# Weights packed on the host and loaded a stage ahead, with one barrier per stage instead of two

## What was changed

- The host writes the weights of each stage into one array of 128 rows (two more for the mix's large matrices), already turned where the kernel needs that, with the vectors behind them as columns, or repeated on all rows.
- Two shared areas of SBUF, `lane_a` and `lane_b`, take the packs in turn: each stage's SyncE stream issues the load of the next stage's pack. The identity, the constant -0.5 and the parity columns are also shared and set once. The first stage's pack is issued ahead of the input. The bfloat16 cast of the causal attention's weights runs at the end of the decay attention.
- The float8 rounding of the last stage's weight, twelve operations of VectorE, is spread over three sequences of the biased attention.
- `HEAD` and the second barrier of a stage are gone; semaphores start from zero.
- In the experts stage GpSimd computes the first three inverse roots before its set-up; in the mix it issues the first gathers before its set-up, ScalarE halves two weights in place, and GpSimd drains explicitly after its last gather of a stage.

```diff
     def block(self):
         self.nc.all_engine_barrier()
-        for sem in self.sems:
-            if sem not in self.no_head:
-                self.nc.sync.sem_inc(sem, HEAD)
-        self.nc.all_engine_barrier()
         return self.ctx.enter_context(self.nc.Block())
+class Shared:
+    def __init__(self, nc, ctx):
...
+        self.ident = sb("ident", [P, P])
+        self.minus_half = sb("minus_half", [P, 2, TB])
+        self.parity = sb("parity", [P, 2])
+        self.a = sb("lane_a", [P, LANE_A])
+        self.b = sb("lane_b", [P, LANE_B])
...
+        self.wt_ffn = sb("wt_ffn", [P, DC, D], BF16)
 def decay_attention
+            sp.dma_start(pack[:, :], ins["pack_dec"]).then_inc(loaded, 16)
             for q in range(4):
                 sp.dma_start(X[:, 8 * q:8 * q + 8, :], x_v[:, 8 * q:8 * q + 8, :]).then_inc(x_in[q], 16)
-            sp.dma_start(w_nat[:, :, :], ins["L0_attn_o_w"]...).then_inc(loaded, 16)
-            with nc.allow_non_contiguous_dma(reason="vectors of 256 numbers"):
...
+            sp.dma_start(sh.a[:, 0:LANE_A - 1], ins["pack_xa"]).then_inc(sh.sems["xa_in"], 16)
...
+            act.wait_ge(sh.sems["xa_in"], 16)
+            act.activation(sh.w_xa, sh.a[:, 0:4 * DC * D]..., ACT.Copy).then_inc(sh.sems["xa_cast"], 1)
 def experts_ffn
+            sp.dma_start(sh.b[:, :], ins["pack_mix"]).then_inc(sh.sems["mix_in"], 16)
...
                     pool.indirect_dma_start(gx[:, j % RING, t, :], None, tokens, ...)
+            pool.drain()
             for i in range(2):
                 pool.wait_ge(kept[i], ...)
 def time_channel_mix, sync
-            for n, m in enumerate(("att_Wk", "att_Wv", "att_Wr", "att_Wo", "ffn_Wr")):
-                sp.dma_start(w_nat[:, n, :, :], ...).then_inc(s_["loaded"], 16)
...
+            sp.dma_start(fk[:, :, :], ins["pack_fk"]...).then_inc(s_["loaded_fk"], 16)
+            sp.dma_start(fv[:, :, :], ins["pack_fv"]...).then_inc(s_["loaded_fv"], 16)
+            sp.dma_start(sh.a[:, :], ins["pack_xb"]).then_inc(sh.sems["xb_in"], 16)
 tensor
-            pe.wait_ge(s_["loaded"], 16 * n_loads)
-            transpose_blocks(pe, blocks, banks, ident[:, :], s_["turned"], s_["freed"])
-            pe.wait_ge(s_["freed"], n_blocks + HEAD)
+            pe.wait_ge(sh.sems["mix_in"], 16)
 scalar, ahead of its loop
+            act.activation(w[:, 3, :, :], w[:, 3, :, :], ACT.Copy, scale=0.5).then_inc(s_["wo_ready"], 1)
             read_input(1)
+            act.wait_ge(s_["loaded_fv"], 16)
+            for g2 in range(HC // 2):
+                act.activation(fv[:, 2 * g2:2 * g2 + 2, :], fv[:, 2 * g2:2 * g2 + 2, :], ACT.Copy, scale=0.5).then_inc(s_["fv_ready"], 1)
 def biased_attention, vector (weigh(n) is the n-th of the twelve steps of quantise_weight)
+                    if b in (1, 2, 3):
+                        weigh(STEPS * (b - 1) + g)
                 chain.close()
+            dve.wait_ge(s_["weighed"], 12)
 def float8_ffn, vector
             measure(2, 0)
             measure(3, 1)
-            quantise_weight()
```

More of the change, by code:

```diff
@@ L66, in make_identity @@
     pool.memset(ident, 0.0).then_inc(sem, 1)
-    pool.wait_ge(sem, 1 + HEAD)
+    pool.wait_ge(sem, 1)
     pool.affine_select(out=ident, in_=ident, compare_op=ALU.not_equal, fill=1.0, base=0,
                        pattern=[[-1, P]], channel_multiplier=1).then_inc(sem, 1)
[L72 to L89, removed]
 def layer_norm_stats(dve, chain, src, stats, aggr, measured):
@@ L228, in decay_attention @@
         p_m = [ph.ps(f"p_m{i}") for i in range(2)]
-        loaded = ph.own("loaded")
-        x_in = [ph.own(f"loaded_x{q}") for q in range(4)]
+        loaded = ph.sem("loaded")
+        x_in = [ph.sem(f"loaded_x{q}") for q in range(4)]
         ident_ready, groups_ready = ph.sem("ident_ready"), ph.sem("groups_ready")
-        turned, freed = ph.sem("turned"), ph.sem("freed")
         qk_ready, coef_sum, consts = ph.sem("qk_ready"), ph.sem("coef_sum"), ph.sem("consts")
@@ L291, in _ @@
         def _(pe):
[L292 to L300, removed]
+            pe.wait_ge(ident_ready, 2)
+            pe.wait_ge(groups_ready, 5)
+            pe.wait_ge(qk_ready, 1)
             pe.matmul(p_t[1][:, 0:DC], groups[:, :], qk[:, :], start=True, stop=True).then_inc(coef_sum, 1)
-            pe.wait_ge(wt_ready, DC + HEAD)
-            pe.wait_ge(consts, 1 + HEAD)
+            pe.wait_ge(wt_ready, DC)
+            pe.wait_ge(consts, 1)
             def turn_input(n, s):
-                pe.wait_ge(normed, n + 1 + HEAD)
+                pe.wait_ge(normed, n + 1)
                 if not first(n):
-                    pe.wait_ge(v_ready, n + HEAD)
+                    pe.wait_ge(v_ready, n)
                 for c in range(DC):
@@ L430, in _ @@
                 chain.close()
-            dve.wait_ge(added, B + HEAD)
+            dve.wait_ge(added, B)
 PAIRS = H // 2
@@ L504, in causal_attention @@
         p_o = ph.ps("p_o")
-        names = ("loaded_w loaded_c ident_ready w_ready consts cast ones_set measured var_eps rstd_ready normed turned_c turned_x "
+        names = ("ident_set consts cast ones_set measured var_eps rstd_ready normed turned_c turned_x "
                  "c_ready x_ready k_proj q_proj v_proj k_read q_read v_read k_ready q_ready v_ready off_ready neg_ready scored shifted exped p_turned p_copied_a p_copied_v "
                  "pv sums_read sums_turned o_ready turned_o oT_ready y_ready y_read y_biased added chain_v chain_p stood_v stood_p").split()
-        s_ = {n: ph.own(n) if n.startswith(OWN) else ph.sem(n) for n in names}
-        ctx_in = [ph.own(f"ctx_in{s}") for s in range(2)]
-        raw_in = [ph.own(f"raw_in{s}") for s in range(2)]
+        s_ = {n: ph.sem(n) for n in names}
+        ctx_in = [ph.sem(f"ctx_in{s}") for s in range(2)]
+        raw_in = [ph.sem(f"raw_in{s}") for s in range(2)]
         block = ph.block()
@@ L553, in _ @@
             load(0, 0, 0)
[L554 to L560, removed]
+            sp.wait_ge(s_["consts"], 1)
+            sp.dma_start(sh.a[:, 0:E * D + E * (HC + DC)], ins["pack_moe"]).then_inc(sh.sems["moe_in"], 16)
             for b, h, s in turns(sp):
@@ L1087, in biased_attention @@
         p_o = ph.ps("p_o")
-        names = ("loaded_w loaded_c ident_ready turned freed consts ones_set measured var_eps rstd_ready normed turned_c turned_x "
+        names = ("weighed consts ones_set measured var_eps rstd_ready normed turned_c turned_x "
                  "c_ready x_ready k_proj q_proj v_proj k_ready q_ready v_ready neg_ready scored shifted exped p_turned p_copied_a p_copied_v "
                  "pv sums_read sums_turned o_ready turned_o oT_ready y_ready y_biased added chain_v chain_p stood_v stood_p").split()
-        s_ = {n: ph.own(n) if n.startswith(OWN) else ph.sem(n) for n in names}
-        ctx_in = [ph.own(f"ctx_in{s}") for s in range(2)]
-        raw_in = [ph.own(f"raw_in{s}") for s in range(2)]
+        s_ = {n: ph.sem(n) for n in names}
+        ctx_in = [ph.sem(f"ctx_in{s}") for s in range(2)]
+        raw_in = [ph.sem(f"raw_in{s}") for s in range(2)]
         block = ph.block()
@@ L1292, in turn_sums @@
                 last.then_inc(s_["sums_turned"], 1)
-            pe.wait_ge(s_["ident_ready"], 2 + HEAD)
-            pe.wait_ge(s_["ones_set"], 1 + HEAD)
-            pe.wait_ge(s_["loaded_w"], 64)
-            blocks = [w_nat[:, n, ot, ct * P:(ct + 1) * P] for n in range(4) for ct in range(DC) for ot in range(DC)]
-            transpose_blocks(pe, blocks, p_s, ident[:, :], s_["turned"], s_["freed"])
-            pe.wait_ge(s_["freed"], 4 + HEAD)
-            pe.wait_ge(s_["consts"], 1 + HEAD)
+            pe.wait_ge(sh.sems["xb_in"], 16)
+            pe.wait_ge(s_["consts"], 1)
             turn_context(0, 0, 0)
@@ L1661, in experts_ffn @@
         p_y = ph.ps("p_y")
-        names = ("loaded ident_ready set_up turned freed measured var_eps rstd_ready normed turned_x xT_ready logits lg_read "
+        names = ("set_up measured var_eps rstd_ready normed turned_x xT_ready logits lg_read "
                  "gap_ready exp_ready both_ready counted owned hot hot_read source_ready gT_turned gT_ready hidden gelu_ready y_ready gy_ready "
                  "chain_v chain_p stood_p").split()
-        s_ = {n: ph.own(n) if n.startswith(OWN) else ph.sem(n) for n in names}
-        stored_x = [ph.own(f"stored_x{i}") for i in range(2)]
-        fed = [ph.own(f"loaded_w{i}") for i in range(RING)]
-        drawn = [ph.own(f"loaded_gx{i}") for i in range(RING)]
+        s_ = {n: ph.sem(n) for n in names}
+        stored_x = [ph.sem(f"stored_x{i}") for i in range(2)]
+        fed = [ph.sem(f"loaded_w{i}") for i in range(RING)]
+        drawn = [ph.sem(f"loaded_gx{i}") for i in range(RING)]
         kept = [ph.sem(f"kept{i}") for i in range(2)]
@@ L1718, in _ @@
         def _(pool):
-            make_identity(pool, ident[:, :], s_["ident_ready"])
+            for b in range(3):
+                wait_alone(pool, s_["stood_p"], (s_["measured"], b + 1))
```

(41 more changed lines are left out.)

871 lines of the change are left out of this document (410 added, 461 removed).

## What the kernel has to compute

```python
x = x + decay_attention(ln(x))               # scan over time per head, RMS norm, one 256x256 projection
x = x + causal_attention(ln(x), ctx)         # 16 heads, bfloat16 rounding, 4 weights of 256x256
x = x + experts_ffn(ln(x))                   # 8 experts 256->1024->256, the best 2 of each token
x = x + time_channel_mix(ln(x))              # WKV scan, then a squared-relu FFN 256->1024->256
x = x + biased_attention(ln(x), ctx, bias)   # 16 heads, 4 weights of 256x256
x = x + float8_ffn(ln(x))                    # input and weight rounded to float8 e4m3, 256->256
```

## Baseline

| what | value |
| --- | --- |
| time of the kernel, median of 3 | 2101.44 us (2100.91 to 2102.62) |
| the profiled execution: its own time, its span | 2094.1 us, 2092.3 us |
| busy share of the span: TensorE, VectorE, ScalarE, GpSimd | 82%, 60%, 54%, 27% |
| mean granted TensorE clock | 0.924 of full speed |
| gap dec to xa, 110 to 125 us: TensorE busy | 4.69 of 15 us, clock 0.50 (0.50 to 130, then 0.99, then 1.00) |
| in it, 115 to 120 us: ScalarE busy | 1.70 us (the cast of xa's weights among it) |
| gap xa to moe, 445 to 455 us: TensorE busy | 0 us, clock 0.50, and 0.50 from there to 480 |
| gap moe to mix: last moe operation ends, first load of mix is issued | 1066.4 us, 1078.71 us |
| mix: GpSimd issues its first eight gathers | 1080.88 to 1091.4 us |
| mix: TensorE and ScalarE turn and evacuate 13 banks of weights | 1097.05 to 1106.7 us |
| gap xb to ffn, 2020 to 2025 us: TensorE busy | 0 us |

### Its profile

How to read it: one execution, slowest core, us unless ns; L and a number is a source line. 1 busy time by engine, 2 the same in 40 slices (tenths; PEclk the granted TensorE clock), 3 DMA queues, 4 the chain that set the end, 5 groups by cost and what they waited for, 6 DMA issues and landing times. The chain is left out here.

```text
span 2092.3 us, 41326 instructions
## 1 busy us (share of the span) xinstructions
PE 1713.1 (82%) x13555; PEld 1422.8 (68%) x13555; DVE 1247.0 (60%) x4323; ACT 1129.2 (54%) x2567; POOL 563.7 (27%) x736
## 2 busy tenths in 40 slices
PE   4757777756499999999944899999976999999944
PEld 3535555545488888889934777777765888888832
DVE  4769999956500101101105899998935888888857
ACT  1269999941122222223314666666635888888845
POOL 2333323221211111101013566666521000000017
PEclk9979999975699999999976999999998999999985
DMA  2020000011565555558930000000002000000002
GB/s 86 1 64 25 17 25 25 2 47 62 186 200 185 167 199 186 168 187 267 322 97 10 21 21 21 21 21 21 11 1 66 22 22 22 22 22 22 2 8 81
DMA packets 112675, 154.69 MB, mean 74 GB/s; under 512 B 11448, under 2 KB 96768, under 8 KB 112352
## 3 DMA queue, kind: packets, MB, share of 16 engines
q1 hardware_dynamic: 96224, 125.25, 18.6%
q0 software_dynamic: 6480, 17.70, 2.8%
q10 hardware_dynamic: 9776, 9.31, 1.3%
HBM read 134.54 MB, written 17.69 MB: 73 GB/s over the span
## 5 line engine op out<-in xcount | busy, mean ns | idle before, releaser
L1885 ACT ACTIVATE moe_hT<-moe_p_h,moe_b 128x256 f32<-128x256 f32 (+1 forms) x344 | 131.5, 433 | 370.0 <-PE moe_p_h L1835 369.7
L1835 PE MATMUL moe_p_h<-moe_gT,moe_w 128*128 128x256 f32 (+1 forms) x1376 | 255.8, 344 | 0.8 <-issue 0.8
L1845 PE MATMUL moe_p_y<-moe_w,moe_hT 128*128 128x256 f32 x1136 | 252.3, 379 | 0.0
L1835 PEld LDWEIGHTS moe_p_h<-moe_gT,moe_w 128*128 128x128 f32 x1376 | 227.4, 192 | 25.6 <-issue 1.2
L1417 ACT ACTIVATE xb_pr<-xb_sc,xb_nmax 128x256 f32<-128x256 f32 x512 | 225.3, 502 | 15.0 <-DVE xb_nmax L1496 14.9
L1845 PEld LDWEIGHTS moe_p_y<-moe_w,moe_hT 128*128 128x128 f32 x1136 | 212.5, 190 | 27.1
L1496 DVE CUSTOM_DVE_ANT_0 xb_sc<-xb_p_s,xb_neg 128x256 f32<-128x256 f32 x512 | 187.1, 420 | 58.8 <-PE xb_p_s L1252 48.7
L885 ACT ACTIVATE xa_pr<-xa_sc,xa_nmax 128x256 f32<-128x256 f32 (+1 forms) x512 | 204.5, 455 | 3.4 <-DVE xa_nmax L967 2.8
L1756 POOL DMA_INDIRECT moe_gx<-moe_tokens,moe_source_i x71 | 67.4, 949 | 460.2 <-PE moe_p_t L1822 400.3
L2015 DVE COPY moe_gT<-moe_p_t 128x512 f32<-128x512 f32 (+1 forms) x43 | 25.7, 599 | 233.8 <-PE moe_p_t L1822 233.8
L2026 DVE TENSOR_TENSOR moe_gy<-moe_p_y,moe_b 128x256 f32<-128x256 f32 x71 | 27.5, 421 | 229.4 <-PE moe_p_y L1845 229.4
(11 more groups left out here) (399 smaller groups left out, 3470.9 us busy)
## 6 DMA issues: line engine op xcount, KB each, us to landing
moe_w<-in_L_ffn_w_dram SPq DMA_DIRECT2D x86, 1024.0 KB
moe_rows_out<-moe_gy ACTq DMA_DIRECT2D x28, 256.0 KB
X<-in_x_dram SPq DMA_DIRECT2D x4, 1024.0 KB, 9.4
xa_ctx<-in_ctx_dram SPq DMA_DIRECT2D x16, 256.0 KB, 2.8
moe_tokens<-moe_XN_s SPq DMA_DIRECT2D x16, 256.0 KB, 2.1
xb_ctx<-in_ctx_dram SPq DMA_DIRECT2D x16, 256.0 KB, 2.8
xb_raw<-in_fside_BxSxS_dram SPq DMA_DIRECT2D x16, 256.0 KB, 3.3
out_dram<-X SPq DMA_DIRECT2D x2, 1280.0 KB, 5.2
```

What stands on the lines that cost most here:

```text
L1835: last = pe.matmul(p_h[n % 3][:, k * width:(k + 1) * width], w1[:, r, ic, (2 * n + k) * P:(2 * n + k + 1) * P], gT[:, r % 2, ic, 0:width], ...
L1845: last = pe.matmul(p_y[:, t * D:(t + 1) * D], hT[:, hc, t * P:(t + 1) * P], w2[:, r, hc, :], start=(hc == 0), stop=(hc == HC - 1))
L1885: last = act.activation(hT[:, 2 * n + k, 0:width], p_h[n % 3][:, k * width:(k + 1) * width], ACT.Gelu, bias=b1[:, bass.ds(e * HC + 2 * n + ...
```

## Expected

The prediction took idle stage starts as the bound, with one barrier, first input and first statistics remaining; 82 us saved less 2 and 2 given back made net 78 us, so 2023 us, range 2000 to 2040.

## Timing with the edit

The edit saved 3.6% of the run time.

| what | before | changed |
| --- | --- | --- |
| median of 4 runs | 2101.18 us (2096.70 to 2102.62) | 2026.78 us (2025.33 to 2027.69) |
| ratio, 95% interval | | 0.9642 (0.9623 to 0.9661) |
| span of the profiled execution | 2092.3 us | 2024.8 us |
| mean granted TensorE clock | 0.924 | 0.931 |
| DMA packets | 112675 | 102049 |

The change made the kernel 74.4 us faster by the medians. The two traces differ by 67.5 us only, because the profiled execution of before took 2094.1 us, less than all four timed ones. What follows by stage is taken from the two traces, so it adds up to 67.5.

A forecast was written before the change was run, and what follows sets the result against it.

The forecast's parts named there:

- That the starts are where the change acts: Between stages: engines stand still there, five of six stages first wait for their own weights; together 82 us to save.
- forecast net of 78 us: Whole kernel: 82 us saved at the stages, less 2 us for quantising steps and 2 us for ScalarE's scaling.
- the 82 forecast: Stage starts, last stage's weight work and barrier: savings of 11, 12, 7, 28, 15, 8 and 1 us, together 82 us.
- First stage: 11 us forecast: First stage's start: the pack lands ahead of the input, and about 11 of 20.2 us of waiting go.
- Causal attention: 12 forecast: Causal attention's start: 17.3 us and the cast's 1.7 become 7, for context and a GpSimd copy; saves 12 us.
- Experts: 7 forecast: Experts' start: GpSimd's set-up goes behind the first roots; saves 7 us.
- Mix: 28 forecast: Mix's start: store and barrier 5 us, eight gathers 12 us; 45.8 becomes about 18, saving 28 us, early drain included.
- Biased attention: 15 forecast: Biased attention's start: 18.5 us of waiting and about 3 of turning and evacuating become 7; saves 15 us.
- its strongest rival: Biased attention: TensorE's clock stays at half for 110 us, adding about 90 us, kernel 2112 us; called unlikely, slower 0.02.
- Last stage: 8 forecast: Last stage: the weight's quantisation, turning and copy stand bare from 2031.0 to 2038.9; removing them saves 8 us.
- 1 for the barrier: Last stage: 1 us saved from the barrier.
- What is given back: Biased attention: 2 us for twelve quantising steps, mostly hidden behind TensorE; mix's fill: 2 us for ScalarE scaling two weights.

## Looking back

### Why the prediction was right, and where it was not

**The main cause.** The kernel is 74.4 us faster because the idle time at the starts of its six stages has shrunk: TensorE is as busy as before (1713.1 and 1710.0 us), and the starts gained 74.9 us in the trace (14.4, 8.6, 5.7, 27.6, 10.0 and 8.6), of which 7.4 were given back within the stages. A third of the gain at the starts, 24.4 us, is semaphore raises, a second barrier and drains that stand there no more; most of the rest is weights that are no longer waited for, turned or rounded there. Net, that leaves 67.5 us between the two traces; the other 7 lie between the profiled execution of the kernel before, which was a quick one, and its median. Undone one at a time on the chip: with the four packs loaded in their own stage the kernel was 15.9 us slower, with the raises and the second barrier back 10.6, with GpSimd's early drains out 8.1, with the first stage's pack behind the input 6.9, with the turning back in the mix 2.6. These add up to 44 us, if their effects can be added. In the trace the last stage gained another 7.4 by the rounding, turning and copy of its weight that left it. The rest, 16 us by the traces and 23 by the medians, was not isolated: 11.5 of it are in the mix, whose first sum had waited 30.1 us for all weights and their turning, and still waits 18.6 when the turning alone is put back, 11.9 without. Packing the small vectors alone, in the kernel before, gave no measurable gain (ratio 0.9995, 0.9978 to 1.0012).

**That the starts are where the change acts** was right. The forecast net of 78 us came near the 74.4 of the medians in part by luck: by the traces, from which the terms can be checked, the starts gave 74.9 us and not the 82 forecast, the stages took back 7.4 and not 4, and the net is 67.5. By stage:

- First stage: 11 us forecast, from a pack that lands ahead of the input; 14.4 in the trace, 1.5 of them raises. The pack landed after 3.9 us, and the path then is the input itself, whose first quarter is there at 7.3.
- Causal attention: 12 forecast, 8.6 measured. The forecast took 19 us (a wait of 17.3 and a cast of the weights, 1.7) down to 7, the time to the turning of the context. But the 17.3 us were idle time of ScalarE that began before the stage before had ended; from that end to the turning it was 15.1 us, and became 4.7, so 10.4 were gained there. (The cast took 1.91 us, and ran before 115 us, not in the stretch from which the 1.7 was read.) The other miss is a path that the forecast left out: the normed input comes later than the context. GpSimd does the mask first, and the norm took 2.19 us instead of 0.73, as it ran beside GpSimd's fill of a tile with ones (1.80 us), which the old kernel had done while it waited for weights:

```profile
94.05 1.80 POOL L596 MEMSET xa_v<- 128x2048 f32 x1
94.14 2.19 DVE L91 TENSOR_SCALAR xa_xn<-X,xa_aggr,xa_rstd 128x256 bf16<-128x256 f32 x2 [3.90 <-POOL xa_rstd L85]
```

- Experts: 7 forecast, from GpSimd's set-up that goes behind the first inverse roots; 5.7 measured, 1.9 of them raises and barrier. The set-up was the right cause: the first statistics had waited for it and not for the weights, whose wait of 11.6 us on TensorE ended only 0.2 us after the first norm had started.
- Mix: 28 forecast, 27.6 measured. The forecast was what must stay, a store that lands, one barrier and eight gathers, 18 us from the experts' last store to the first root in place of 45.8; it became 18.2. The gathers set the start now. Of the 27.6, 3.2 are raises and 5.8 the drain.
- Biased attention: 15 forecast, 10.0 measured. This is the step that failed most. The wait for weights, their turning and copy went as forecast: the context's turning gained 16.1 us. But then the fill took 17.8 us instead of 11.7, because TensorE ran it at a granted clock of 0.50, that is 1.2 GHz: eight matmuls took 3.78 us instead of 1.99. The kernel before had turned 16 blocks of weights there, and the clock rose to 0.93 and 1.00 behind them. With 16 transposes put back, read by nothing, the fill took 13.5 us and the kernel 2021.3 instead of 2026.8 us. The prediction had named a clock that stays at half as its strongest rival, but for 110 us of the stage and 90 us of time; it lasted some 19 us and cost 6, and the sum of 82 us had no term for it. (Of the rival's own sum, 2023 and 90 make 2113, not 2112.)
- Last stage: 8 forecast for the rounding, turning and copy of its weight, 7.4 measured; 1 for the barrier, 1.2 measured.

**What is given back**, 4 us forecast, was 7.4 in the trace: 2.9 in the biased attention, 2.0 in the experts, 1.6 in the mix, 0.9 in the first two stages. The forecast had 2 for the twelve rounding steps in the biased attention. With them left out the kernel took 2.4 us less by the medians and that stage 0.5 us less in the trace, so at most 2 us or so, and not their 6. It had 2 for ScalarE's scaling of two weights in the mix; that was 2.80 us of work, and was not taken out alone. Another part is the biased attention's last projection, which took 3.43 us instead of 1.99, at a clock of 0.68 in its stretch. The change does not always bring that: the same projection took 3.42 to 3.53 us in five of the variants of the changed kernel, but 1.99 in two, that with the raises put back and that with the packs loaded in their own stage. Between executions stages in which nothing was changed differ by up to 3 us, so the rest is not to be told from chance.

**Raises, barriers and drains** were not priced one by one in the forecast, but only inside the starts; they are 24.4 of the 74.9 us, a third. Put back alone, the raises and the second barrier lengthened the six gaps by 1.5, 3.1, 1.9, 3.2, 2.3 and 1.5 us for 21, 40, 28, 50, 35 and 16 raises, which makes, as an estimate, about 0.06 us for each.

On the clock, the Trainium skill says (TensorE: Matmul & The Clock Gate, section "Part 1: The HAM clock gate") that a gate gives TensorE half or full clock by how busy it has lately been. The trace agrees: the granted clock was 0.50 for 19 us behind the gap (1512 to 1531 us); with 16 transposes at the start it was 0.50 while most of them ran, 1.00 for some 6 us behind them, and 0.50 again from 1523 to 1526, after TensorE had paused for 1.4 us between the first projection and the next turning.

On the norm beside the fill, the Trainium skill says (SBUF — State Buffer, section "SBUF: two separate sides") that VectorE and GpSimd share a pair of ports as an exclusive lock: a GpSimd operation, or a VectorE operation of certain kinds (one in a 2-port mode, or one with two SBUF inputs against a GpSimd operation that reads SBUF), takes it by starting first, and the other is blocked for the whole instruction. The trace agrees in its times, though it does not show the mode of an operation: the norm started 0.09 us after the fill and took 2.19 us instead of 0.73, and two operations of two elements a row took 1.79 us beside the same fill in the biased attention, where they had taken 0.36.

### What to carry to other kernels

At a stage's start ask what the first useful operation waits for once the weights are there, for that bounds the gain: here the first input, the gathers, a barrier, or GpSimd's set-up of constants. Count the plain semaphore raises and the drains at a boundary as work: a third of this gain was theirs. And when work at a start is taken away from TensorE, look at the clock of what follows; sixteen transposes whose result nothing read made the kernel 5.5 us faster by the medians, and their stage 4.1 us shorter in the trace.

### What the runs showed of the hardware that was not expected

- Transposes of float32 blocks against an identity lift the granted clock: with 16 of them, which took 3.2 us and ran mostly at 0.50, it was 1.00 for the next 6 us; without them it stayed at 0.50 for 19 us.
- GpSimd's gathers, though the last one of the experts was issued some 39 us before that stage's last store, cost the end of their stage 5.8 and 5.4 us when GpSimd had not drained before; the 64 gathers of the mix cost as much as the 71 of the experts.
- Twenty small loads fewer changed the wait for a stage's loads by 2.2 and 3.0 us only, and the time of the kernel by nothing measurable (ratio 0.9995).
- A fill of a 128x2048 tile by GpSimd (1.80 us) and two VectorE operations of two elements a row, started 0.04 us after it, ended together: they took 1.79 us, where they had taken 0.36.
